# Moving the auxiliary-bank work of a software-pipelined rational convolution one step earlier

### What is the reference?

```python
def _L2_conv_ref(x, A, Bc):
    K = 3
    DEG_P = 6
    DEG_Q = 4
    B, C, H, W = x.shape
    pad = (K - 1) // 2
    xp = jnp.pad(x, ((0, 0), (0, 0), (pad, pad), (pad, pad)))
    wins = jnp.stack([xp[:, :, i:i + H, j:j + W] for i in range(K) for j in range(K)])
    pw = wins[..., None] ** jnp.arange(DEG_P, dtype=x.dtype)
    P = jnp.einsum('pbchwi,fcpi->fpbchw', pw, A)
    Q = 1.0 + jnp.abs(jnp.einsum('pbchwi,fcpi->fpbchw', pw[..., 1:1 + DEG_Q], Bc))
    out = jnp.sum(P / Q, axis=(1, 3))
    return jnp.transpose(out, (1, 0, 2, 3))
...
x = x + _L2_conv_ref(_gn(x), L2_conv_A, L2_conv_Bc)
```

### Which lines change?

The summing burst 0 goes from n = 3 to n = 2 of its sub. The gather and the centre sums lagged 12 steps, now 11 (one less than `s - LAG_SUM`). LAG_LATE, the lag of VectorE's addition into O and of ScalarE's copy into CS, goes from 13 to 12, and with it the number of steps ahead of the hardware loop. Bursts 1 to 3, the copy into S and all products stay where they are.

```diff
-LAG_ROOT, LAG_SQ_ACT, LAG_SQ, LAG_P, LAG_MUL, LAG_SUM, LAG_COPY, LAG_LAST, LAG_LATE = 1, 3, 7, 8, 8, 10, 11, 12, 13
-BURSTS = {3: 0, 4: 1, 6: 2, 7: 3}
+LAG_ROOT, LAG_SQ_ACT, LAG_SQ, LAG_P, LAG_MUL, LAG_SUM, LAG_COPY, LAG_LATE = 1, 3, 7, 8, 8, 10, 11, 12
+BURSTS = {2: 0, 4: 1, 6: 2, 7: 3}
...
                         last.then_inc(summed, 1)
-                    m = s - LAG_LAST
+                    m -= 1
                     if m < 0:
                         return
                     sub, n = divmod(m, NPAIR2)
```

### What does the profiler show before the change?

How to read it: one execution, slowest core, us unless ns; L and a number is a source line. 1 busy time by engine, 2 the same in 40 slices (tenths; PEclk the granted TensorE clock), 3 DMA queues, 4 the chain that set the end, 5 groups by cost and what they waited for, 6 DMA issues and landing times. The chain is left out here.

```text
span 9845.8 us, 141494 instructions
## 1 busy us (share of the span) xinstructions
PE 8108.7 (82%) x35042; PEld 2751.7 (28%) x35042; DVE 7794.0 (79%) x9341; ACT 7518.2 (76%) x8315; POOL 6167.6 (63%) x3354
## 2 busy tenths in 40 slices
PE   5999999999999995306888888888888888882788
PEld 2333333333333331101222222222222222220233
DVE  6777777777777776866888888888888888884787
ACT  4766666666666664556999999999999999992887
POOL 3555555555555553006988988988888898892111
PEclk9999999999999998658999999999999999996899
DMA  2000000000000001253223223223223223325554
GB/s 85 13 12 11 11 13 11 12 11 11 13 11 12 11 9 77 89 181 95 59 62 69 60 62 70 62 60 69 64 58 69 67 58 65 68 58 136 133 138 120
DMA packets 258449, 565.42 MB, mean 57 GB/s; under 512 B 71659, under 2 KB 179787, under 8 KB 244183
## 3 DMA queue, kind: packets, MB, share of 16 engines
q1 hardware_dynamic: 221746, 536.51, 22.4%
q0 software_dynamic: 35744, 17.87, 1.0%
HBM read 367.15 MB, written 186.72 MB: 56 GB/s over the span
## 5 line engine op out<-in xcount | busy, mean ns | idle before, releaser
L1226 POOL TENSOR_TENSOR l_a<-l_a 128x1018 f32<-128x1018 f32 x2117 | 3919.3, 1883 | 520.7 <-ACT l_a L1389 520.7
L1351 DVE TENSOR_TENSOR l_r<-l_pps,l_a 128x509 f32<-128x509 f32 x4234 | 2655.2, 680 | 553.6 <-PE l_pps L1239 522.3
L1389 ACT ACTIVATE l_a<-l_a 128x2036 f32<-128x2036 f32 x1194 | 2269.2, 1901 | 22.4 <-ACT l_a L1382 22.2
L1382 ACT ACTIVATE l_a<-l_qps 128x1018 f32<-128x1018 f32 x1593 | 1606.6, 1018 | 403.3 <-PE l_qps L1239 397.3
L1239 PE MATMUL l_qps<-l_mv,wst 123*128 123x509 bf16 x4248 | 1292.3, 386 | 690.5 <-DMA l_mv<-pw 408.6
L599 POOL TENSOR_TENSOR a_pr<-a_pr 128x768 f32<-128x768 f32 x384 | 896.4, 2334 | 798.0 <-DVE a_pr L537 782.2
L1239 PE MATMUL l_pps<-l_mv,wst 123*128 123x509 bf16 x4234 | 1343.1, 384 | 27.1 <-DVE l_r L1351 19.2
L1292 PE MATMUL l_aux<-l_r,l_sums 128*32 128x509 f32 x8448 | 1159.0, 615 | 178.8 <-ACT l_cs L1412 118.4
L675 ACT ACTIVATE a_g<-a_fps 128x512 f32<-128x512 f32 x1152 | 645.4, 595 | 744.7 <-PE a_fps L419 624.2
L1357 DVE TENSOR_SCALAR l_a<-l_qps 128x1018 int32<-128x1018 int32 x796 | 961.3, 1208 | 9.6 <-PE l_qps L1239 8.0
L537 DVE TENSOR_TENSOR a_pr<-a_qkv,a_at 128x768 f32<-128x768 f32 x576 | 855.1, 1537 | 2.2
(11 more groups left out here) (180 smaller groups left out, 11912.3 us busy)
## 6 DMA issues: line engine op xcount, KB each, us to landing
l_mv<-pw SPq DMA_DIRECT2D x1608, 79.5 KB
l_gx<-g SPq DMA_DIRECT2D x66, 1040.0 KB
l_sh<-planes SPq DMA_DIRECT2D x536, 127.2 KB, 6.5
planes<-l_s SPq DMA_DIRECT2D x66, 1018.0 KB, 4.6
a_xt<-g SPq DMA_DIRECT2D x192, 160.0 KB, 3.3
pw<-pw_hi SPq DMA_DIRECT2D x20, 1000.0 KB
pw<-pw_mid SPq DMA_DIRECT2D x20, 1000.0 KB
pw<-pw_lo SPq DMA_DIRECT2D x20, 1000.0 KB
```

The costliest lines, as they stand in the source:

```text
L1226: g.tensor_tensor(a, a, a, ALU.mult).then_inc(sq_p, 1)
L1351: v.tensor_tensor(to, pps[:, (2 * m + h) % P_BANKS, 0:SUB], pair_of(A, m)[:, h, :], ALU.mult).then_inc(mul_done, 1)
L1382: s_.activation(pair_of(A, s), q, ACT.Abs).then_inc(abs_a, 1)
L1389: s_.activation(a, a, ACT.Abs_reciprocal_sqrt, bias=1.0).then_inc(root_done, GROUP)
```

### What were the times without the change?

| | before |
|---|---|
| median of 3 runs | 9847.68 us |
| the profiled execution's own time | 9847.68 us |
| its span in the profile | 9845.8 us |
| layer 2, first to last product | 4502 to 8926 us |
| TensorE busy, whole span | 8108.7 us (82%) |
| VectorE busy | 7794.0 us (79%) |
| ScalarE busy | 7518.2 us (76%) |
| GpSimd busy | 6167.6 us (63%) |

### What happened to the run time?

New time over old: 1.0079, so slower.

The changed kernel takes 9932.45 us (median, 9913.86 to 9944.8) against 9850.25 us for the kernel before, timed beside it (9842.79 to 9868.75): ratio 1.0079, 95% interval 1.0056 to 1.0102. It is slower by 82 us.

What follows compares the result with a forecast made beforehand. ScalarE was taken to bound layer 2 (3034 of 3300 us busy), with TensorE's one-bank handovers deciding. Net +0.5 us x 66 = 33 us, plus 14 at loop ends, 47 shaded to 37: 9885 us, range 9822 to 9945.

Steps and rivals of the forecast that it cites:

- Sub 2 loses: Layer 2, gather handover: a product moves behind the waiting gather, ScalarE's absolute value comes 2.0 us later, 0.9 recovered; loss 1.1 us.
- Sub 3 gains: Layer 2, centre sums: TensorE's 2.15 us wait goes, but a delayed product leaves the next root gaining about 0.6 us.
- The other bursts 0 cost nothing: Layer 2, other subs: first burst moved from n=3 to n=2 fills or makes idle of similar size; nothing.
- The loop ends add 14 us: At 11 loop ends TensorE stalls 4.58 us; one root less queued and early gain lost add 1.3 us, 14 together.
- The strongest counter-case: Layer 2: 12 A pairs absorb product delays, sub 3 keeps 1.85 us, sub 2 costs 1.1; -50 us, 9798 us; faster 0.22.

### Why was the prediction right in direction, and where its terms were mis-sized?

**The main cause.** The change is slower because the gather of sub 2 (the matmuls that bring the shifted planes into the shared PSUM bank `aux`) was issued one step earlier, while ScalarE's copy out of that bank, which it waits for, was not. TensorE issues in order, so the Q and P products of the next step stood behind a wait that grew from 1.0 to 2.2 us. With this handover alone moved (gather, addition into O and the burst 0 behind them) the kernel took 9968.86 us against 9850.03, +119 us. In its trace the stretch from ScalarE's copy of sub 2's sum to its copy of sub 3's grew by 134.0 us over the layer, and the other three stretches of a supertile kept their lengths within 1.3 us. The earlier centre sums of sub 3 paid a part of it back: moved alone, that handover made the kernel 48 us faster. The Trainium skill, "PSUM — Partial Sum Buffer", section "Engine vs sequencer instructions", says that "MATMULs start and complete in program order"; the trace agrees: in the changed kernel the products at 6074.81 us came right behind the gather at 6073.81, though they use other banks.

**Sub 2 loses, named rightly, sized too low.** The prediction held that a Q product moves from ahead of the gather to behind it, that ScalarE gets it 2.0 us late and recovers 0.9 at a later idle time: 1.1 us per supertile, 73 us. Measured: 1.43 us in an undisturbed supertile, 94 us, and 130.1 us with all supertiles. Two things failed. First, ScalarE's product came 1.86 us late, but of the later idle time of 0.94 us, which the prediction had counted as recovered, 0.49 stayed: 1.86 + 0.49 - 0.94 = 1.41 us. Secondly, the low clock was left out: 43 of 66 gathers were followed by pairs of matmuls that took up to 1.06 in place of 0.60 us, and those stretches lasted 17.87 us in the mean, the other 23 lasted 16.99. With the wait filled by eight unused matmuls the slow pairs went, and 37.8 us with them. With only the Q products put ahead of the gather, another 28 us went as well (66.2 in all) and the kernel was level with the one before (ratio 0.9996), as the gain at sub 3 pays for what is left. The remaining 64 us of the 130 (1093.2 - 1029.3) were not split by a run. That kernel's trace shows VectorE waiting 1.15 us for P products behind the gather and 0.80 us for those behind burst 0, where before the change it waited 0.36 us in all at this place, and ScalarE, which comes to wait 0.98 us more behind it. How much the P products and how much the earlier burst 0 take of it stays open.

**Sub 3 gains, named rightly, sized too low.** The prediction held that TensorE's wait of 2.15 us for the copy into CS goes, but that the centre sums wait for the plane copy and VectorE then holds the root back, leaving a gain of 0.6 us, 40 us in all. Both new waits are there in the timelines of the changed kernel:

```profile
6091.37 1.92 PE L1309 MATMUL l_aux<-l_rc,l_sums 128*32 128x509 f32 x16 [1.11 <-ACT l_s L1404]
...
6095.58 1.06 PE L1292 MATMUL l_aux<-l_r,l_sums 128*32 128x509 f32 x8 [0.37 <-ACT l_cs L1412]
```

```profile
6093.94 1.02 ACT L1382 ACTIVATE l_a<-l_qps 128x1018 f32<-128x1018 f32 x1 [0.91 <-PE l_qps L1239]
...
6100.01 1.90 ACT L1389 ACTIVATE l_a<-l_a 128x2036 f32<-128x2036 f32 x1 [0.83 <-DVE l_a L1357]
```

The undisturbed gain is 0.76 us, 50 us in all. But the low clock that followed 24 of the 55 long waits before went too, and the stretch gained 1.46 us in the mean where no loop ends (19.85 to 18.39). Moved alone, with the loop cut left as it was, this handover made the kernel faster: 9801.59 us, ratio 0.9952 (0.994 to 0.9965). The low clock thus moved from one handover to the other: 24 stretches that were 1.6 us longer by it, 38 us, at sub 3 before, and 37.8 us at sub 2 after. It nearly cancels and did not decide the sign.

**The other bursts 0 cost nothing: wrong, by a small term.** Burst 0 is the first of the four summing bursts of a sub, and the prediction put those that follow no moved handover at nothing. Those of subs 1 and 2 moved alone made the kernel slower, ratio 1.0035 (1.0013 to 1.0056), 28 us by the medians and 18 us by the two stretches that they touch. In the one from sub 1 to 2 ScalarE's root waits 0.6 us for an absolute value of VectorE, a wait that the kernel before did not have.

**The loop ends add 14 us: near in size, but not for its whole reason.** The prediction gave two reasons: one root less is queued ahead of the stall, and the gain at sub 3 is lost there. The gain was lost: the ten stretches sub 3 to 0 with a loop end lasted 23.76 us before and 23.83 after, while their neighbours gained 1.46, and 10 x 1.53 = 15 us. The stall did not grow, and it was misread. It is not 4.58 us at each of 11 loop ends but at every second of ten, with 3.2 us at the others; after the change it is 3.8 and 4.0 in turn, and the mean is 3.9 us in both kernels. Cutting the loop one step earlier even helped: with the changed schedule and the old cut, which lies behind burst 0, such a stretch takes 26.20 us, over ten loop ends 24 us more. The lost gain thus makes up the whole term. About half of it was the low clock, which the prediction did not have, so that the size came near is partly luck. Why the later cut is dearer was not tried.

**The sum.** The prediction added 33 + 14 = 47 us and took off 10 without a measured ground; the measured change is +82 us by the medians and +67.5 us within layer 2 by the trace. Against the trace the stretch with the gather was 57 us dearer than forecast (130.1 for 73) and the stretch from sub 3 to 0, loop ends included, 54 us cheaper (-79.6 for 14 - 40 = -26). These two misses cancel almost wholly, and that the forecast came near is partly luck. What is left is the 17 us of the other bursts 0 and the 10 taken off. The strongest counter-case, that the twelve pairs of blocks buffered for ScalarE's results would absorb the late products, did not happen: ScalarE waited 1.86 us for the late product within the same stretch.

### What carries over to other kernels?

When a shared buffer changes hands and the engine that reuses it issues in order, what counts is how much independent work has been issued ahead of the wait: moving the reuse earlier without moving its releaser only puts products behind a longer wait. Move each handover by itself, since here the gather's was worth +119 us and the centre sums' -48. Look for idle time on TensorE that recurs, not only for what it delays: a wait of 2.2 us cost 0.6 us more in the mean through the clock behind it.

### What did the runs show of the hardware that was not expected?

- The granted clock fell from 1.00 to 0.50 after waits that are short and regular. Waits of 2.19 us ahead of the gather were followed by slow pairs 43 of 66 times, waits of 2.15 us for CS 24 of 55 times in the kernel before, waits of 1.76 us none of 66 times, and with the wait filled none. Whether it fell varied from supertile to supertile with the same wait. The Trainium skill, "TensorE: Matmul & The Clock Gate", section "HAM oscillation — how this bites in real kernels", describes a kernel that falls back to the half clock at every recurring wait for data. The granted clock here agrees on the two levels, but it fell behind 43 of 66 waits and not behind every one, and the wait was for ScalarE's copy and not for a DMA.
- The end of the hardware loop costs more than its own wait: after the change the stretch with it is 5.4 us longer than its neighbours (23.83 against 18.39), the wait 3.8 or 4.0. TensorE's products behind it can also run at the lower clock: a pair took 1.03 us behind the wait of 4.00 us, but 0.60 behind one of 3.24 us in the kernel before, the second line below. With the loop cut one step later in the changed kernel the stretch was 2.4 us longer.

```profile
6164.62 1.03 PE L1239 MATMUL l_qps<-l_mv,wst 123*128 123x509 bf16 x2 [4.00 <-issue]
```

```profile
6524.79 0.60 PE L1239 MATMUL l_qps<-l_mv,wst 123*128 123x509 bf16 x2 [3.24 <-issue]
```
